# A body of its own for attention's last pair, and a new order in set-up and loop

## What was changed

The last pair gets a body of its own on each engine. In it two units run side by side: a second PSUM place (`last_ps`) and a second tile for the transposed weights (`last_pT`). The first feed-forward pair is loaded, normalised, transposed, modulated and split inside it, and the store of the last x1 moves to SyncE, where only the load of the last feed-forward pair waits for it. In the loop one projection of v moves from a pair's body to the end of the body before, the output projection goes ahead of the first product with v, and the sums over the edge mask and their weighing come later. In set-up the condition is loaded first, TensorE multiplies identity matrices before its first work, waits are per part of the weights, GpSimd makes one split, VectorE takes three copies of projections, and the first row maxima come sooner. Two more feed-forward pairs stand outside the loop. Counting and signatures that follow from this are left out.

```diff
@@ -104,16 +104,19 @@
     ident_steps = sem("ident_steps")
     COL_OF = (0, 1, 3, 4, 5)
+    WARM, AWAKE = 10, 6
     ROW_OF = 2
+    def load_condition(sp):
+        sp.dma_start(cT[:], a["cT"]).then_inc(cond_loaded, 16)
     def sync(sp):
-        sp.dma_start(cT[:], a["cT"]).then_inc(cond_loaded, 16)
         sp.dma_start(w_mod[:], a["w_mod"].rearrange("p (j f) -> p j f", j=6)).then_inc(wmod_loaded, 16)
...
@@ -197,27 +203,51 @@
+    def split_keys(pool):
+        cols = slice(ORDER[1] * SPLIT, (ORDER[1] + 1) * SPLIT)
+        pool.wait_ge(hi_ready, 2)
+        pool.tensor_tensor(g.wq_lo[:, cols], w_raw[:, cols], g.wq_hi[:, cols].bitcast(F32),
+                           ALU.subtract).then_inc(g.part_split[1], 1)
...
+    def multiply_identity(pe, count):
+        for n in range(count):
+            pe.matmul(g.bank[2][:, 0:128], g.ident[:], g.ident[:], start=True, stop=True)
     def tensor(pe):
+        pe.wait_ge(ident_steps, 2)
+        multiply_identity(pe, WARM)
         pe.wait_ge(silu_steps, 3)
         pe.wait_ge(wmod_loaded, 16)
         for n, j in enumerate(COL_OF):
             last = pe.matmul(col_ps[:, n, :], w_mod[:, j, :], siluT[:], start=True, stop=True)
         last.then_inc(cols_ready, 1)
+    def make_rows(pe):
         pe.matmul(row_ps[:, 0, :], siluT[:], w_mod[:, ROW_OF, :], start=True, stop=True)
         pe.wait_ge(wself_loaded, 16)
         pe.matmul(row_ps[:, 1, :], cT[:], g.w_self[:, 1, :], start=True, stop=True).then_inc(rows_ready, 1)
-        pe.wait_ge(ident_steps, 2)
+    def wait_high(pe, steps):
+        pe.wait_ge(hi_ready, steps)
+    def wait_columns(pe):
+        pe.wait_ge(cols_saved, 2)
...
@@ -390,22 +424,22 @@
-    V1, XT, OUT, QK0, QK1, V0 = ((0, 1), 2, 3, (4, 5, 6, 7), (8, 9, 11, 12), (10, 13))
+    V1, XT, OUT, QK0, QK1, V0 = ((14, 1), 2, 3, (4, 5, 6, 7), (8, 9, 11, 12), (10, 13))
     TASKS = 14
...
@@ -486,8 +529,10 @@
         def body(i):
             normalise(i, 1)
+            normalise(i, 2)
+            if isinstance(i, int) and i == 0:
+                pool.wait_ge(g.kept_loaded, KEPT * 16)
             edges.parts["weigh"](pool, i)
-            normalise(i, 2)
             if more(i, -1):
                 pool.wait_ge(x1_stored, i * 16)
...
@@ -503,16 +548,22 @@
+        def last_body():
+            normalise(LAST, 1)
+            ffn.parts["rstd_first"](pool)
+            normalise(LAST, 2)
+            normalise(LAST, 3)
+            edges.parts["weigh"](pool, LAST)
+            ffn.parts["rstd_second"](pool)
+            pool.wait_ge(x1_stored, LAST * 16)
+            add_bias(LAST)
+        run_bodies(pool, body, last_body)
...
@@ -592,8 +647,15 @@
             wait_bank(pe, i, OUT)
-            pe.wait_ge(turn_saved[0], i * 8 + 1)
+            if isinstance(i, int) and i == 1:
+                pe.wait_ge(g.kept_loaded, KEPT * 16)
+                pe.wait_ge(g.w1_split, 1)
+            if not (isinstance(i, int) and i == PAIRS):
+                pe.wait_ge(turn_saved[0], i * 8 + 1)
             for b in range(2):
+                if isinstance(i, int) and i == PAIRS:
+                    pe.wait_ge(turn_saved[0], LAST * 8 + 1 + WEIGHTED[2 + b])
                 for c in range(CHUNKS):
                     last = pe.matmul(proj_ps[1][:, b * D:b * D + D], oT[:, b, c, :], g.w_out[:, c, :],
                                      start=(c == 0), stop=(c == CHUNKS - 1))
...
@@ -604,14 +666,13 @@
             scores(i, 2, i - 1, QK1)
             turn_p(i, 0, 0)
+            project_v(i, V1[1], 1, 1)
             turn_p(i, 0, 1)
-            project_v(i, V1[0], 1, 0)
-            project_v(i, V1[1], 1, 1)
             if nxt:
                 turn_x(i)
-            probs_v(i, 0)
             if more(i, -1):
                 project_out(i)
+            probs_v(i, 0)
             scores(i, 3, i - 1, QK1)
             turn_p(i, 1, 0)
...
@@ -643,20 +704,76 @@
                 project_v(i, V0[1], 0, 1)
+                project_v(i, V1[0], 1, 0)
             probs_v(i, 3)
+        def turn_last(unit, grp):
+            pe.wait_ge(p_ready, LAST * 8 + (2 * unit + grp + 1))
+            if grp == 0 and unit == 0:
+                pe.wait_ge(turn_saved[0], LAST * 8 + 1)
+            elif grp == 0 and unit == 1:
+                wait_saved(pe, LAST - 1, V1[0])
+            elif grp == 0:
+                pe.wait_ge(turn_saved[0], LAST * 8 + 1 + WEIGHTED[unit - 2])
+            else:
+                pe.wait_ge(turn_saved[1], LAST * 4 + (unit + 1))
+            dst = t_ps[1] if grp else last_ps[unit % 2]
+            for m in range(4):
+                last = pe.transpose(dst[:, m * T:m * T + T], p[:, unit % 2, 4 * grp + m, :], g.ident[:])
+            last.then_inc(turn_full[grp], 1)
+        def last_probs_v(unit):
+            half, b = unit // 2, unit % 2
+            if half:
+                wait_saved(pe, LAST - 1 + b, V1[b])
+            else:
+                wait_saved(pe, LAST - 1, V0[b])
+            pe.wait_ge(turn_saved[0], LAST * 8 + 1 + TURNED[unit])
+            pe.wait_ge(turn_saved[1], LAST * 4 + (unit + 2))
+            for j in range(4):
+                for e in range(2):
+                    head = 8 * half + 2 * j + e
+                    last = pe.matmul(last_ps[unit % 2][64 * e:64 * e + 64, j * T:j * T + T],
+                                     v[:, b, head * DH:head * DH + DH], last_pT[unit % 2][:, 2 * j + e, :],
+                                     start=True, stop=True)
+            last.then_inc(turn_full[0], 1)
+        def last_body():
+            scores(LAST, 2, LAST - 1, QK1)
+            project_v(LAST, V1[1], 1, 1)
+            turn_last(0, 0)
+            turn_last(0, 1)
+            scores(LAST, 3, LAST - 1, QK1)
+            turn_last(1, 0)
+            turn_last(1, 1)
+            project_out(LAST)
+            pe.wait_ge(exp_done, LAST * 32 + 24)
+            ffn.parts["turn_first"](pe)
+            last_probs_v(0)
+            last_probs_v(1)
+            turn_last(2, 0)
+            turn_last(2, 1)
+            turn_last(3, 0)
+            turn_last(3, 1)
+            last_probs_v(2)
+            last_probs_v(3)
         setup.tensor(pe)
         turn_x(-1)
+        setup.parts["stay_awake"](pe)
         pe.wait_ge(xT_split, 2)
-        pe.wait_ge(g.split_ready, 2)
-        for k in QK0:
+        project_qk(-1, QK0[0], parts=(0, 1))
+        for k in QK0[1:]:
             project_qk(-1, k)
-        pe.wait_ge(g.split_ready, 4)
-        project_qk(-1, QK1[0])
+        setup.parts["make_rows"](pe)
+        project_qk(-1, QK1[0], parts=(2, 3))
+        setup.parts["wait_columns"](pe)
         scores(0, 0, -1, QK0)
         project_qk(-1, QK1[1])
-        pe.wait_ge(g.split_ready, 5)
+        pe.wait_ge(g.part_split[4], 1)
         project_v(-1, V0[0], 0, 0)
         pe.wait_ge(g.row_steps, 2)
...
@@ -665,9 +782,9 @@
         project_qk(-1, QK1[3])
         project_v(-1, V0[1], 0, 1)
-        pe.wait_ge(g.kept_loaded, KEPT * 16)
-        pe.wait_ge(g.split_ready, 7)
-        run_bodies(pe, body)
+        pe.wait_ge(g.part_split[5], 1)
+        project_v(-1, V1[0], 1, 0)
+        run_bodies(pe, body, last_body)
         project_out(PAIRS)
     def scalar(act):
...
@@ -702,9 +819,8 @@
         def body(i):
             nxt = more(i, 1)
+            save_v(i, V1[1], 1, 1)
             save_turned(i, 0)
-            save_v(i, V1[0], 1, 0)
-            save_v(i, V1[1], 1, 1)
             exps(i, 2, 0, 8)
             edges.parts["cast"](act, i)
...
@@ -732,24 +848,36 @@
-            if not nxt:
-                ffn.parts["load_gelu"](act)
-            if nxt:
-                exps(i, 5, 0, 2)
+            if nxt:
                 save_qk(i, QK1[3])
-                exps(i, 5, 2, 6)
+                exps(i, 5, 0, 4)
                 save_v(i, V0[1], 0, 1)
+                exps(i, 5, 4, 4)
+                save_v(i, V1[0], 1, 0)
+        def last_body():
+            save_v(LAST, V1[1], 1, 1)
+            act.wait_ge(turn_full[1], LAST * 4 + 1)
+            exps(LAST, 2, 0, 8)
+            act.wait_ge(turn_full[1], LAST * 4 + 2)
+            exps(LAST, 3, 0, 8)
+            edges.parts["cast"](act, LAST)
+            ffn.parts["load_gelu"](act)
+            save_turned(LAST, 2)
+            act.wait_ge(turn_full[1], LAST * 4 + 4)
+            act.activation(last_pT[1][:, 4:8, :].rearrange("p m t -> p (m t)"), t_ps[1],
+                           ACT.Copy).then_inc(turn_saved[1], 1)
+            ffn.parts["modulate_first"](act)
         setup.scalar(act)
         for k in QK0 + QK1[:2]:
             save_qk(-1, k)
         exps(0, 0, 0, 8)
-        save_v(-1, V0[0], 0, 0)
-        save_qk(-1, QK1[2])
         save_qk(-1, QK1[3])
         exps(0, 1, 0, 8)
-        save_v(-1, V0[1], 0, 1)
-        run_bodies(act, body)
+        save_v(-1, V1[0], 1, 0)
+        run_bodies(act, body, last_body)
     def vector(dve):
         def ln_moments(i):
...
@@ -829,7 +957,6 @@
             save_turned(i, 0)
             if nxt:
                 modulate(i)
```

(169 more changed lines are left out.)

34 lines of the change are left out of this document (19 added, 15 removed).

## What the kernel has to compute

```python
mod = jax.nn.silu(c) @ W_mod + b_mod
sh_msa, sc_msa, g_msa, sh_mlp, sc_mlp, g_mlp = jnp.split(mod, 6, axis=-1)
x = x + g_msa * _attention(_modulate(_layernorm(x), sh_msa, sc_msa), W_qkv, W_out, b_out)
x = x + g_mlp * _ff(_modulate(_layernorm(x), sh_mlp, sc_mlp), W1, b1, W2, b2)
# _attention: 16 heads of 64; softmax(q k / 8) v, then W_out
# _ff: gelu(x W1 + b1) W2 + b2, 512 hidden
# then the graph layer, from x, the condition and an integer mask (32, 128, 128, 11)
```

## The kernel as it stood

| what | before |
|---|---|
| time, median of 3 runs | 697.74 us |
| the profiled execution's own time | 695.44 us |
| its span in the profile | 693.9 us |
| TensorE busy | 639.3 us (92%) |
| ScalarE busy | 477.3 us (69%) |
| VectorE busy | 457.4 us (66%) |
| GpSimd busy | 314.3 us (45%) |
| mean granted TensorE clock | 0.985 of full speed |

### Its profile

One profiled execution on the slowest core, in us unless ns is written; L12 is line 12 of the kernel. 1 busy time (PEld: TensorE's weight loads), 2 busy tenths in 40 slices (PEclk: granted clock), 3 DMA queues, 4 the chain that ended last, 5 costly groups with the idle time before them and its releaser, 6 DMA issues.

```text
span 693.9 us, 17154 instructions
## 1 busy us (share of the span) xinstructions
PE 639.3 (92%) x5496; PEld 555.7 (80%) x5496; DVE 457.4 (66%) x995; ACT 477.3 (69%) x1709; POOL 314.3 (45%) x358
## 2 busy tenths in 40 slices
PE   5789999999999999999999999659997999999995
PEld 4678888888888888888888888559995888888884
DVE  4556757657657657666666664547755787778775
ACT  4867967977977977967868878348874555555552
POOL 2344444444444443453443443526644446544651
PEclk9999999999999999999999999989998999999998
DMA  7212021121120120220220220113341111121111
GB/s 234 71 27 51 23 56 41 31 56 33 38 56 26 46 56 17 54 56 10 61 56 8 57 57 1 47 54 99 111 126 45 44 49 55 53 60 45 45 31 32
DMA packets 65069, 36.77 MB, mean 53 GB/s; under 512 B 15680, under 2 KB 62816, under 8 KB 65040
## 3 DMA queue, kind: packets, MB, share of 16 engines
q1 hardware_dynamic: 63328, 31.99, 17.1%
q0 software_dynamic: 1712, 4.41, 2.1%
HBM read 30.05 MB, written 6.34 MB: 52 GB/s over the span
## 4 chain that ended last, share of the span: by engine, by line
PE 72%; ACT 10%; DVE 8%; issue 5%; SPq 2%; DMA 1%; POOL 0%; DVEq 0%; POOLq 0%; ACTq 0%
PE banks L571 9%; PE banks L586 7%; PE banks L560 7%; ACT p L698 7%; PE banks L1535 6%; PE banks L1509 5%; PE banks L533 5%; PE banks L534 4%; PE banks L535 4%; PE banks L1073 4%; PE banks L1499 3%; PE banks L1491 2%; PE banks L545 2%; PE banks L546 2%; PE banks L544 2%
## 5 line engine op out<-in xcount | busy, mean ns | idle before, releaser
L483 POOL TENSOR_TENSOR p<-p,p_rsum 128x512 f32<-128x512 f32 x128 | 130.4, 1040 | 129.8 <-DVE p_rsum L799 129.8
L698 ACT ACTIVATE p<-banks,neg_max 128x128 f32<-128x128 f32 x512 | 182.3, 392 | 0.5 <-DVE neg_max L792 0.5
L676 ACT ACTIVATE wide<-banks 128x512 f32<-128x512 f32 x128 | 78.3, 612 | 73.2 <-PE banks L535 70.6
L698 ACT ACTIVATION_READ_ACCUMULATOR p<-banks,neg_max 128x1 f32 x512 | 119.8, 234 | 0.0
L810 DVE COPY oT<-banks 128x512 f32<-128x512 f32 x64 | 44.0, 688 | 77.6 <-PE banks L586 77.6
L571 PE MATMUL banks<-ident,p 128*128 128x128 f32 x512 | 74.6, 279 | 15.9 <-DVE oT L810 15.9
L792 DVE TENSOR_REDUCE neg_max<-banks 128x8 f32<-128x1024 f32 x64 | 77.5, 1211 | 17.6 <-PE banks L560 16.1
L533 PE MATMUL banks<-xT_hi,w_qkv_hi 128*128 128x256 f32 x256 | 83.9, 328 | 4.4 <-DVE w_qkv_lo L197 2.5
L1419 POOL TENSOR_TENSOR g_k_block<-blockmask,g_kT 128x640 f32<-128x640 f32 x32 | 49.4, 1569 | 68.7 <-ACT g_kT L1615 68.7
L571 PEld LDWEIGHTS banks<-ident,p 128*128 128x128 f32 x512 | 55.6, 141 | 24.5 <-issue 17.8
L560 PE MATMUL banks<-wide 64*128 64x128 f32 x1024 | 74.4, 285 | 0.2 <-ACT wide L676 0.2
(11 more groups left out here) (145 smaller groups left out, 1414.6 us busy)
## 6 DMA issues: line engine op xcount, KB each, us to landing
early<-in_mask SPq DMA_DIRECT2D x16, 220.0 KB
early<-in_mask SPq DMA_DIRECT2D x80, 44.0 KB
x_in<-in_x SPq DMA_DIRECT2D x16, 128.0 KB, 2.1
x_gb<-in_x SPq DMA_DIRECT2D x16, 128.0 KB, 2.2
gate_msa<-rows_scratch SPq DMA_DIRECT2D x16, 128.0 KB, 3.1
gate_b_out<-rows_scratch SPq DMA_DIRECT2D x16, 128.0 KB, 3.5
f_x_in<-x_scratch SPq DMA_DIRECT2D x16, 128.0 KB, 2.7
f_x_res<-x_scratch POOLq DMA_DIRECT2D x16, 128.0 KB, 2.9
```

The lines of the kernel that those rows point to most:

```text
L483: pool.tensor_tensor(p[:, par, heads, :], p[:, par, heads, :], p_rsum[:, par, heads].unsqueeze(2).broadcast_to([128, 4, T]), ALU.mult).the ...
L676: act.activation(dst, proj_ps[k % 2], ACT.Copy).then_inc(proj_saved[k % 2], 1)
L698: act.activation(p[:, par, m, :], s_ps[par][:, e, j, :], ACT.Exp, bias=neg_max[:, par, 4 * e + j:4 * e + j + 1], accum_out=p_sum[:, par, m ...
```

## Forecast, written ahead of the run

TensorE was taken to bound the kernel from set-up to the end of attention, busy 29.32 us of 30. Savings of 5 (loop), 16.5 (seam) and 5 us (start) summed to 26.5 us, giving 671 us, range 661 to 683.

## On the chip

Change in run time: -3.6%.

| | before | after |
|---|---|---|
| time, median | 699.06 us (4 runs) | 673.68 us (4 runs) |
| ratio, 95% interval | | 0.964 (0.958 to 0.970) |
| the profiled execution's own time | 695.44 us | 673.12 us |
| its span | 693.9 us | 671.5 us |
| TensorE busy | 639.3 us (92%) | 642.2 us (96%) |

One execution of the changed kernel took 787.69 us at a mean granted clock of 0.746 and is left out of the ratio; the other three took 673.12 to 673.76 us.

The account below looks back on a forecast made before the run.

Parts of the forecast that it names:

- 5 us in attention's loop: Attention's loop: projection ahead of the product with v, so the residual runs under that product; about 5 us of 15.9 us waits.
- 16.5 us at the seam: Last pair's scores to first feed-forward product: 15 us from fewer waits, 2.5 us from the clock, 1 us returning; 16.5 us.
- 5 us at the start: Set-up and first body: earlier maxima, copies given to VectorE and no wait on the sum of cells; about 5 us.
- the product at 460.14 us: End of the seam: taken as the first feed-forward product, with the last pair's scores starting at 424.26 us.
- the store and the load of x1: Seam, behind the last residual: TensorE waits for a store of 2.33 us and the load behind it, 2.23 us.
- The fall of the clock at the seam: Seam: clock at 0.50 of full speed for 5 us; said to go, worth about 2.5 us.
- The loss of up to 2 us a body: Loop, way to the other side: weighing ahead of third normalisation, save of v behind last exponentials; 2 us a body, about 700 us.
- earlier row maxima: Start: row maxima wait behind the second x's load, the last splits and w1; part of the start's 5 us.
- copies given to VectorE: Start: copies go to VectorE; part of the start's 5 us, with no size of its own.
- no wait for the sum of cells: Start: the save of oT waits behind the sum of cells (36.27 us); removing this is part of the start's 5 us.

## Afterwards

### Why the prediction was right, and which of its steps were not

The prediction said 671 us (661 to 683); 673.68 us were measured. It was a sum of three terms: 5 us in attention's loop, 16.5 us at the seam between attention and feed-forward, 5 us at the start. The traces show 8.1, 10.1 and 7.9 us. One term was 6.4 us too large and the two others 6.0 us too small, so that the total came within 3 us of the measured time is in part luck.

The main cause of the result is that TensorE, which bounds attention, waits less for the other engines. By the traces, 10.1 us come at the seam, where two units of the last pair run side by side (5.5 us by the end of the last output projection) and the first feed-forward pair is ready behind them (3.3 us more). In the loop 8.1 us come, because the residual and the save behind it no longer stand behind a sum over the edge mask and a save of v is made earlier. At the start it is 7.9 us, 1.65 us of which belong to the profiled execution of before and not to the change. The profiled execution of the changed kernel then gave 3.6 us back in work that the change leaves as it was, so the two traces differ by 22.4 us and the medians by 25.4 us.

**The seam was said to be worth 16.5 us; it was 10.1 us.** With attention's last body and the feed-forward start put back as before, and all else kept, the kernel took 683.76 us against 673.68 us. In the traces of the kernel before and the changed one, counted from the last pair's scores, the last output projection ended 5.5 us sooner, the first feed-forward pair's product came 8.8 us sooner, the second pair's 9.3 us, and the second output product 10.1 us. Two steps failed. First, the product at 460.14 us was read as the first feed-forward product. It was the second pair's; the first pair's was at 453.08 us. Second, the forecast had nothing left to wait for once the store and the load of x1 were gone. The second pair's product waited 5.15 us before and still 4.66 us after. In both kernels its modulation needs columns that VectorE copies behind the last residual and the third pair's moments, and in both the last residual stands behind the graph's mask on GpSimd and the constants made from it on VectorE. Moving the sums over the edge mask later, another part of the change, added GpSimd's weighing (1.91 us) and the label sums (0.98 us) to this chain. When the mask alone was made in set-up, the second pair came 1.9 us sooner and the wait was 2.74 us. With the constants, the label sums and the column copies moved as well it came 3.2 us sooner, the wait was 1.48 us, and the kernel took 665.93 us. In that kernel's profiled execution the second output product came 4.65 us sooner, 1.5 us of it by the clock. The rest of the shortfall, under 2 us, was not traced to one step, and no run took the own body's parts (two units side by side, the first pair inside it, the store on SyncE) one by one.

**The fall of the clock at the seam was said to go; it stayed.** The granted clock was 0.50 from 436 to 438 us in the changed kernel, behind 4.66 us without a product, and also with 2.74 us of wait (mask moved). With 1.48 us of wait it stayed at 1.00. That the shorter wait kept it up is not shown: behind the same wait of 2.9 us for the first feed-forward pair, the kernel before ran at 1.00 (452 to 454 us), and the kernel with only the output projection moved, whose code is the same there, at 0.50. The Trainium skill's page "TensorE: Matmul & The Clock Gate", section "Part 1: The HAM clock gate (the "warmup" mystery)", has this gate at 1.2 GHz or 2.4 GHz and at no step between. The rows at 0.50 and 1.00 agree. The row at 0.81 (434 to 436 us) holds a change of level: the products in it start 0.12 us apart until 435.2 us and 0.21 us apart from 435.4 us on.

**The loop was said to gain 5 us by running the residual under the product with v; it gained 8.1 us, and not by that move alone.** With the output projection moved ahead of the product with v and nothing else, a body took 26.43 us against 26.44 us, and the kernel 0.998 of before (0.995 to 1.001). The residual stayed behind a sum over the edge mask that waits for ScalarE's cast, and the projection got a wait of 0.26 us for a save of v. With the sums moved as well a body took 26.03 us and the kernel 0.987 of before; in the changed kernel, where a projection of v also moves a body earlier, it is 25.86 us. Each of the moves has one wait to remove, and the swap alone only shifted it. The loss of up to 2 us a body that the prediction feared from GpSimd's and ScalarE's new order did not come: TensorE was busy for 29.97 us of 30 between 110 and 140 us. The Trainium skill's page "TensorE: Matmul & The Clock Gate", section "Architectural detail: the array is 16× 32×32, not 1× 128×128", says that the queues of ScalarE and VectorE are strictly first in, first out. The traces agree: in the changed kernel the last residual's product had ended at 428.57 us, and VectorE began the residual at 430.60 us, behind the constants.

**The start was said to gain 5 us; the traces differ by 7.85 us.** Its terms were earlier row maxima, copies given to VectorE, and no wait for the sum of cells (a sum over the edge mask) in the first body. Three parts can be told apart. First, 1.65 us belong to the profiled execution of before: the kernel with only the projection swapped has the same code up to the second body and began it at 52.49 us instead of 54.14 us. At 37 us it was 0.37 us ahead, and the rest came while the clock of before stood at 0.84 and 0.82 (35 to 45 us), against 1.00. Second, with the sums moved the second body began at 50.60 us, 1.9 us sooner, as TensorE's wait in the first body fell from 3.47 to 0.39 us. Third, the 4.3 us that remain come with the new order in set-up, which no run took apart but for the identity products that it adds. These are worth nothing that could be seen: without them the second body began 0.09 us later and the kernel took 674.15 us. The row maxima wait for the load of the second x (17.7 us), and the scores are early enough either way.

**Nothing was said to be lost later, and no loss by the change is shown.** From the second output product to the end of the span it took 225.95 us before and 229.55 us after; in the changed kernel the granted clock was 0.50 to 0.55 at the entry to the graph phase and in the tail. But the kernel with only the projection swapped, whose code there is that of before, took 229.6 us (465.38 to 695.0 us), and the changed kernel with the old seam 226.2 us. So the 3.6 us are within what executions of the same code differ by. Which execution keeps the clock over such a stretch was not settled.

### What to carry to other kernels

When a wait ends on an in-order engine, list all that stands ahead of the released instruction in that engine's program; a swap on the waiting engine moves nothing while an unrelated task, itself waiting for a third engine, is still in front. When two phases are joined, check the second item of the new phase and not only the first: here a mask, constants and a column copy, which had stood in the old chain all along, and sums that another part of the same change had moved there, were what ended last. Compare traces at the same piece of work, and name that piece by its instruction order before putting a price on the stretch ahead of it. Before a difference in unchanged work is put down to the change, look at the same stretch in another execution.

### What the runs showed of the hardware

The scatter between executions goes with the granted clock. The kernel before took 695.15 us at a mean clock of 0.985 and 701.88 us at 0.968 in runs side by side; the kernel with the mask, the constants, the label sums and the column copies moved out of the seam took 663.73 us at 0.998 and 671.33 us at 0.977. That is 3.6 to 4 us for each 0.01, more than several of the edits here are worth.

At the start the granted clock of the profile and the pace of the products differ. In the kernel before the projections from 12.02 us on started 0.21 us apart, and from 17.9 us on 0.12 us apart, while the stretch from 10 to 15 us shows a granted clock of 1.00:

```profile
10.00:15.00 5.00, 2.98 (x14) 3.01 (x15) 4.48 (x12) 3.48 (x7) 0.00 (x0) 1.00 1.08 319
```

```profile
17.07 0.41 PE L535 MATMUL banks<-xT_hi,w_qkv_lo 128*128 128x256 f32 x1
17.28 0.41 PE L533 MATMUL banks<-xT_hi,w_qkv_hi 128*128 128x256 f32 x1
...
18.06 0.28 PE L534 MATMUL banks<-xT_lo,w_qkv_hi 128*128 128x256 f32 x1
18.18 0.28 PE L535 MATMUL banks<-xT_hi,w_qkv_lo 128*128 128x256 f32 x1
```

Further on in the same trace such products start 0.21 us apart where the clock is shown at 0.50 (from 460.5 to 461.6 us), and 0.12 us apart where it is shown at 1.00 (453.3 to 453.9 us). So in these traces the level at the start is read from the time between products.
